# One attend group of eight heads per channel, run one step after its scores

**Trace summary.** How to read it: one execution, slowest core, us unless ns; L and a number is a source line. 1 busy time by engine, 2 the same in 40 slices (tenths; PEclk the granted TensorE clock), 3 DMA queues, 4 the chain that set the end, 5 groups by cost and what they waited for, 6 DMA issues and landing times.

```text
span 1636.9 us, 46269 instructions
## 1 busy us (share of the span) xinstructions
PE 1445.5 (88%) x11952; PEld 1247.4 (76%) x11952; DVE 1178.3 (72%) x4129; ACT 1037.0 (63%) x3303; POOL 987.8 (60%) x1733
## 2 busy tenths in 40 slices
PE   5545899999999999999999999999999999999996
PEld 1204788888887888888888888888888888888885
DVE  3303777777787878777787777777787878777774
ACT  1215666666676676666776676666676667666762
POOL 0002766676666667666666667666666667666662
PEclk8957999999999999999999999999999999999999
DMA  9896677787778777887778777787777777777773
GB/s 350 318 345 137 146 155 155 155 170 148 157 156 169 157 161 151 163 166 155 157 156 171 159 158 153 163 167 152 157 156 170 159 151 154 168 162 157 158 151 55
DMA packets 187239, 276.14 MB, mean 169 GB/s; under 512 B 24144, under 2 KB 126416, under 8 KB 185168
## 3 DMA queue, kind: packets, MB, share of 16 engines
q1 hardware_dynamic: 184672, 272.13, 74.7%
q10 hardware_dynamic: 2544, 3.74, 0.8%
HBM read 122.09 MB, written 19.46 MB: 86 GB/s over the span
## 4 chain that ended last, share of the span: by engine, by line
PE 38%; DMA 23%; POOL 17%; issue 12%; DVE 6%; ACT 2%; SPq 1%; POOLq 1%; ACTq 0%; DVEq 0%
DMA TP<-filters_dram 17%; POOL PR L880 10%; PE T_bank L417 7%; PE C_bank L196 7%; PE C_bank L227 6%; POOL XR L888 5%; DMA pair_sb<-in_pairT 5%; PE A_bank L434 4%; PE C_bank L198 4%; PE C_bank L206 3%; PE S_bank L393 3%; DVE Y L796 2%; PE C_bank L211 2%; POOL TYS L867 2%; ACT U L622 1%
## 5 line engine op out<-in xcount | busy, mean ns | idle before, releaser
L593 ACT ACTIVATE PR<-PR,neg_max 128x256 f32<-128x256 f32 x1024 | 515.8, 510 | 289.7 <-DVE neg_max L742 289.6
L880 POOL TENSOR_SCALAR PR<-PR,inv_sum 128x256 f32<-128x256 f32 x1024 | 498.8, 502 | 173.2 <-DVE inv_sum L751 171.1
L742 DVE CUSTOM_DVE_ANT_0 PR<-S_bank,PB 128x256 f32<-128x256 f32 x1024 | 390.6, 419 | 112.5 <-DMA PB<-pb_dram 66.2
L417 PE MATMUL T_bank<-ident_sb,PR 128*128 128x128 f32 x2048 | 322.3, 280 | 105.0 <-POOL PR L880 98.9
L417 PEld LDWEIGHTS T_bank<-ident_sb,PR 128*128 128x128 f32 x2048 | 225.3, 141 | 168.7 <-issue 128.5
L206 PE MATMUL C_bank<-TYS,US 128*128 128x256 f32 x1152 | 260.8, 316 | 2.9 <-ACT U L622 2.9
L393 PE MATMUL S_bank<-STACK 128*128 128x256 f32 x1024 | 233.5, 310 | 9.3 <-DVE neg_max L742 7.3
L196 PE MATMUL C_bank<-TP,X 128*128 128x256 f32 x768 | 233.3, 386 | 6.5 <-issue 4.7
L607 ACT COPY PT<-T_bank 128x512 f32<-128x512 f32 x384 | 223.5, 582 | 3.1 <-PE T_bank L417 2.9
L593 ACT ACTIVATION_READ_ACCUMULATOR PR<-PR,neg_max 128x1 f32 x1024 | 200.8, 196 | 0.0
L206 PEld LDWEIGHTS C_bank<-TYS,US 128*128 128x128 f32 x1152 | 175.8, 190 | 29.9 <-ACT U L622 29.3
(11 more groups left out here) (64 smaller groups left out, 2492.5 us busy)
## 6 DMA issues: line engine op xcount, KB each, us to landing
STACK<-QKS SPq DMA_DIRECT2D x1016, 128.0 KB, 2.5
TP<-filters_dram SPq DMA_DIRECT2D x192, 256.0 KB, 5.3
pair_sb<-in_pairT SPq DMA_DIRECT2D x16, 2048.0 KB, 9.8
XT<-in_xT SPq DMA_DIRECT2D x64, 256.0 KB, 2.9
XR<-in_x SPq DMA_DIRECT2D x64, 256.0 KB, 6.2
out<-OUT SPq DMA_DIRECT2D x64, 256.0 KB, 5.7
pb_dram<-pb_stage ACTq DMA_DIRECT2D x64, 32.0 KB
W<-in_w SPq DMA_DIRECT2D x4, 256.0 KB, 12.6
```

Of the source, the lines that this page charges most:

```text
L417: last = nc.tensor.transpose(T_bank[h % 2][:, j * L + b * P:j * L + (b + 1) * P], PR[:, h, b, j * P:(j + 1) * P], ident_sb[:, :])
L593: nc.scalar.activation(PR[:, h, b, :], PR[:, h, b, :], ACT.Exp, bias=neg_max[:, h, b:b + 1], scale=-1.0, accum_out=row_sum[:, h, b:b + 1]) ...
L742: nc.vector.tensor_tensor_reduce(out=PR[:, h, b, :], in0=S_bank[h % 2][:, b * L:(b + 1) * L], in1=PB[:, h, b, :], scale=-1.0, scalar=3.0e3 ...
L880: nc.gpsimd.tensor_scalar(PR[:, h, b, :], PR[:, h, b, :], inv_sum[:, h, b:b + 1], 1.0, ALU.mult, ALU.mult).then_inc(norm_done, 1)
```

**Timings so far.**

| what | before |
|---|---|
| median of three runs | 1638.97 us (1635.56 to 1639.71) |
| profiled execution, span | 1636.9 us |
| PE busy | 1445.5 us (88%) |
| DVE busy | 1178.3 us (72%) |
| ACT busy | 1037.0 us (63%) |
| POOL busy | 987.8 us (60%) |
| DMA queue q1, share of 16 engines | 74.7% |
| granted PE clock, 400 to 1300 us | full |

**Reference program.**

```python
# layer 0, per channel n
q = (msa @ Wq + bq).reshape(B, N, L, H, Hd)          # k and v in the same way; H = 8, Hd = 32
scores = jnp.einsum('bnihd,bnjhd->bnhij', q, k) / jnp.sqrt(jnp.float32(Hd))
scores = scores + jnp.transpose(pair @ Wpb + bpb, (0, 3, 1, 2))[:, None]
attn = jax.nn.softmax(scores, axis=-1)
attn_out = jnp.einsum('bnhij,bnjhd->bnihd', attn, v).reshape(B, N, L, D)
x = msa + attn_out @ Wo + bo
x = (x - mu) * jax.lax.rsqrt(var + EPS) * gamma + beta
# layers 1, 2, 3, per channel: k is an outer product of two short filters
y = jnp.fft.irfft2(u_f * k_f, s=(fft_size, fft_size))[..., :L, :L]
out = y + x * bias[:, None, None]
```

**Patch.**

`attend` handles all eight heads at once and stands in step n+1, behind the first side of convolution 0; the semaphore counts follow from that. The order inside the step changes on every engine: on PE `values(n)` comes first, transposes 6 and 7 of the channel before follow one another, and transposes 0 to 5 stand later against their scores. `split`, `split_xt` and `split_toeplitz` are cut into a high and a low half that other work can stand between. On SP the load of the third Toeplitz tile, which waits for the end of the last convolution of the step, comes ahead of the stacks 1, 2 and 3. The arithmetic is unchanged. The parts cut from the diff are the definitions of the halves (the same instructions as before, one per function) and the counts of `av_done`.

```diff
@@ -319,23 +319,32 @@
                     if exists(n) and exists(n + 1):
                         stack(sp, n + 1, c)
+                def next_xt():
+                    if exists(n) and exists(n + 2):
+                        sp.wait_ge(xts_ready, 2 * n + 4)
+                        load_xt(n + 2)
+
+                def next_x():
+                    if exists(n - 1) and exists(n):
+                        sp.wait_ge(res_done, n)
+                        load_x(n)
+
+                def store():
+                    if exists(n - 2):
+                        sp.wait_ge(x_ready, 3 * (n - 2) + 3)
+                        sp.dma_start(out[bass.ds(n - 2, 1), :, :].rearrange("a (b p) d -> p (a b) d", p=P),
+                                     OUT[:, :, :]).then_inc(out_stored, 16)
+
                 next_toeplitz(0)
+                next_x()
+                next_xt()
                 next_stack(0)
+                next_toeplitz(1)
+                next_toeplitz(2)
                 next_stack(1)
-                if exists(n) and exists(n + 2):
-                    sp.wait_ge(xts_ready, 2 * n + 4)
-                    load_xt(n + 2)
                 next_stack(2)
-                next_toeplitz(1)
-                if exists(n - 1) and exists(n):
-                    sp.wait_ge(res_done, n)
-                    load_x(n)
                 next_stack(3)
-                next_toeplitz(2)
-                if exists(n - 2):
-                    sp.wait_ge(x_ready, 3 * (n - 2) + 3)
-                    sp.dma_start(out[bass.ds(n - 2, 1), :, :].rearrange("a (b p) d -> p (a b) d", p=P),
-                                 OUT[:, :, :]).then_inc(out_stored, 16)
+                store()
             over_channels(sp, step)
             sp.wait_ge(out_stored, 16 * N)
...
@@ -418,22 +427,20 @@
                                                    PR[:, h, b, j * P:(j + 1) * P], ident_sb[:, :])
                 last.then_inc(t_done, 1)
-            def attend(n, q):
-                if not exists(n):
-                    return
-                pe.wait_ge(pt_even, 4 * n + (2 * q + 2))
-                pe.wait_ge(pt_odd, 4 * n + (2 * q + 2))
-                if q == 0:
-                    pe.wait_ge(v_ready, n + 1)
-                    wait(pe, res_done, n)
-                else:
-                    pe.wait_ge(ao_low, 2 * n + 1)
-                for j in range(B):
-                    for c in range(4):
-                        h = 4 * q + c
-                        last = nc.tensor.matmul(A_bank[1][32 * c:32 * c + 32, q * L:(q + 1) * L],
-                                                V[:, j, HD * h:HD * (h + 1)], PT[:, h, j, :],
-                                                start=(j == 0), stop=(j == B - 1))
+            def attend(n):
+                if not exists(n):
+                    return
+                pe.wait_ge(pt_even, 4 * n + 4)
+                pe.wait_ge(pt_odd, 4 * n + 4)
+                pe.wait_ge(v_ready, n + 1)
+                wait(pe, res_done, n)
+                for q in range(Q):
+                    for j in range(B):
+                        for c in range(4):
+                            h = 4 * q + c
+                            last = nc.tensor.matmul(A_bank[1][32 * c:32 * c + 32, q * L:(q + 1) * L],
+                                                    V[:, j, HD * h:HD * (h + 1)], PT[:, h, j, :],
+                                                    start=(j == 0), stop=(j == B - 1))
                 last.then_inc(av_done, 1)
             def project_out(n):
...
@@ -492,36 +499,35 @@
             def step(n):
                 early = isinstance(n, int) and n == 0
-                scores(n, 0)
                 if not early:
                     values(n)
+                scores(n, 0)
                 transposes(n - 1, 6)
+                transposes(n - 1, 7)
                 scores(n, 1)
-                transposes(n - 1, 7)
                 conv(n - 2, 0, 0)
+                attend(n - 1)
                 scores(n, 2)
-                attend(n - 1, 1)
-                transposes(n, 0)
+                scores(n, 3)
                 if not early:
                     next_q(n + 1)
-                scores(n, 3)
+                scores(n, 4)
                 conv(n - 2, 0, 1)
+                next_k(n + 1)
+                scores(n, 5)
+                transposes(n, 0)
+                conv(n - 2, 1, 0)
+                scores(n, 6)
                 transposes(n, 1)
-                next_k(n + 1)
-                scores(n, 4)
-                conv(n - 2, 1, 0)
+                project_out(n - 1)
+                conv(n - 2, 1, 1)
                 transposes(n, 2)
-                project_out(n - 1)
-                scores(n, 5)
-                conv(n - 2, 1, 1)
                 transposes(n, 3)
-                scores(n, 6)
-                transposes(n, 4)
                 scores(n, 7)
                 conv(n - 2, 2, 0)
-                attend(n, 0)
+                transposes(n, 4)
+                transposes(n, 5)
                 conv(n - 2, 2, 1)
-                transposes(n, 5)
             over_channels(pe, step)
...
@@ -622,31 +628,30 @@
                 nc.scalar.copy(U[:, :], C_bank[0][:, L:2 * L]).then_inc(u_ready, 1)
             def step(n):
-                exps(n, 0)
                 copy_pt(n - 1, 6)
                 copy_u(n - 2, 0)
+                exps(n, 0)
                 exps(n, 1)
-                exps(n, 2)
+                copy_ao(n - 1, 0)
+                copy_v(n)
                 copy_ao(n - 1, 1)
-                copy_v(n)
-                copy_pt(n, 0)
                 if exists(n + 1):
                     copy_q(n + 1)
+                exps(n, 2)
                 exps(n, 3)
+                exps(n, 4)
                 if exists(n + 1):
                     copy_k(n + 1)
-                exps(n, 4)
                 copy_u(n - 2, 1)
+                copy_pt(n, 0)
+                exps(n, 5)
+                exps(n, 6)
                 copy_pt(n, 2)
-                exps(n, 5)
                 copy_pt(n, 3)
-                exps(n, 6, (0,))
                 copy_u(n - 2, 2)
-                exps(n, 6, (1,))
                 copy_pt(n, 4)
+                copy_pt(n, 5)
                 exps(n, 7)
-                copy_ao(n, 0)
-                copy_pt(n, 5)
             over_channels(act, step)
...
@@ -807,34 +821,36 @@
                                                    ALU.mult, ALU.add).then_inc(x1_ready, 1)
             def step(n):
+                copy_pt(n - 1, 7)
                 maxima(n, 0)
+                maxima(n, 1)
+                image_low(n - 2, 0)
+                maxima(n, 2)
+                maxima(n, 3)
+                maxima(n, 4)
+                inverse(n, 0)
+                inverse(n, 1)
+                image(n - 2, 0)
                 attention_low(n - 1, 0)
-                copy_pt(n - 1, 7)
-                inverse(n, 0)
-                maxima(n, 1)
-                maxima(n, 2)
-                image_low(n - 2, 0)
-                inverse(n, 1)
+                attention_low(n - 1, 1)
                 inverse(n, 2)
-                attention_low(n - 1, 1)
-                maxima(n, 3)
-                image(n - 2, 0)
-                split(n + 1, 0, q_ready)
+                split_high(n + 1, 0, q_ready)
+                maxima(n, 5)
                 inverse(n, 3)
+                split_low(n + 1, 0)
+                maxima(n, 6)
+                image_low(n - 2, 1)
+                split_high(n + 1, 1, k_ready)
+                inverse(n, 4)
                 copy_pt(n, 1)
-                maxima(n, 4)
-                split(n + 1, 1, k_ready)
-                inverse(n, 4)
-                image_low(n - 2, 1)
-                maxima(n, 5)
+                residual(n - 1)
                 image(n - 2, 1)
-                residual(n - 1)
-                maxima(n, 6)
                 inverse(n, 5)
                 statistics(n - 1)
-                image_low(n - 2, 2)
+                split_low(n + 1, 1)
                 maxima(n, 7)
                 inverse(n, 6)
+                image_low(n - 2, 2)
                 centre(n - 1)
                 inverse(n, 7)
                 normalised(n - 1)
...
@@ -897,19 +921,24 @@
             def step(n):
                 normalise(n - 1, 7)
                 if exists(n + 1):
-                    split_xt(n + 1)
+                    split_xt_high(n + 1)
+                toeplitz_high(n - 2, 1)
+                if exists(n + 1):
+                    split_xt_low(n + 1)
                 normalise(n, 0)
-                split_toeplitz(n - 2, 1)
                 normalise(n, 1)
+                toeplitz_low(n - 2, 1)
+                bias_x(n - 1)
                 normalise(n, 2)
-                split_toeplitz(n - 2, 2)
                 normalise(n, 3)
-                split_toeplitz(n - 1, 0)
-                bias_x(n - 1)
                 normalise(n, 4)
+                toeplitz_high(n - 2, 2)
```

(47 more changed lines are left out.)

**Estimate beforehand.** PE was taken to set the pace, busy 279.61 of 300 us, losing one ordering wait per step. The terms summed as 1639 - 86 - 6 + 15 = 1562 us, range 1538 to 1622 us.

**After the run.** Run time went up by 12.3%.

The changed kernel takes 1844.4 us (median of 4 runs, 1841.16 to 1845.19), the kernel before 1637.26 us (4 runs, 1635.33 to 1639.71). The ratio is 1.1232 with a 95% interval of 1.1198 to 1.1266: 12% slower.

A forecast was written before the change was run, and what follows sets the result against it.

The forecast's parts named there:

- The step that failed: At the step's end, stack 1, behind a Toeplitz load, lands about 5 us after it; scores 2 stand at about 6 us.
- 5.26 us for two stacks: Stack DMAs in the profile before: the prediction said two stacks took 5.26 us to land.
- the burst: Stacks 1 to 3 issued together at the step's end; with transpose 7's wait, put at 0.25 us a step, 15 us.
- The strongest way to a slower kernel: Late Toeplitz load and three stacks: PE waits say 2 us a step, about 1675 us; slower had chance 0.12.
- the old wait: Transpose 4 on PE waits for POOL's normalisation of a head, 67.5 us in 48 steps; expected to go.
- its 1.41 us a step: PE's gain from removing the normalisation wait: 1.41 us in about 61 full steps, 86 us.
- The attend group: One attend group on PE in place of two saves a change of shape, perhaps 0.1 us a channel, 6 us.
- The feared wait at transpose 7: Transpose 7 on PE, about 6 us behind scores 7, waits up to 0.4 us while exponential 7 waits on ACT.

The follow-up runs named there:

- the last kernel: Changed kernel with SyncE's order of before, XT's low half right behind its high half, and the keys' low half early: 1617.51 us, ratio 0.9926.

**Why the prediction was wrong.**

The change was forecast at 1562 us, and 1844.4 us was measured.

- **The main cause is one DMA load in SyncE's order.** The change puts the load of Toeplitz tile 2 between stack 0 and stacks 1 to 3. Stack 1 then lands 13.2 us after stack 0 is first issued, and scores 2 wait for it, 4.06 us in the step read; all waits for stacks are 3.88 us a step (160.9 us of the 1100, times a step of 26.54 us). With that one load moved behind stack 3 and all else as changed, the kernel took 1636.67 us, 208 us less, and the ratio to the kernel before was 1.0021 (1.0004 to 1.0037). Four fifths of what the move wins in the step read is landing time (2.57 of 3.25 us), and one fifth is SyncE's own time. With two Toeplitz loads ahead of stack 1 the DMA engines were 86 to 95% busy and moved 80 to 88 GB/s; with one they moved 138 to 170. That the load is the cause is shown by moving it. How it lengthens the landing is read from these rows and was not tried. Its late release, the last convolution of the step, had no part: that had ended 0.7 us before SyncE reached the load.
- **The clock made the wait dearer.** While PE stood still for 4.06 us its granted clock fell, and it was 0.50 (1.2 GHz) from 812 to 818 us; the query projection took 2.76 us, and with tile 2 moved 1.57 us at a clock of 1.00. This is one of the longer stretches: the mean clock of 0.94 makes some 3 us a step at the lower level, an estimate (0.06 times 2 times 26.54 us). Over the loop PE's busy time is 1.01 us a step larger, beside 2.47 us more of idle time. How much of the 1.01 us is the clock was not separated: the kernel with SyncE's old order and XT's two halves together, with five short waits a step, had 22.2 us of busy time a step at a clock of 1.00, against 21.56 us in the kernel before. The prediction had no term for it.
- **The step that failed** was the one that put stack 1 about 5 us after the end of the step, ahead of scores 2 at about 6 us. It landed 10.7 us after the last convolution (802.54 to 813.20 us), and scores 2 were ready for it 6.7 us after. The prediction took "5.26 us for two stacks" as their time to landing. It was SyncE's issuing time, 0.66 us for each of eight DMAs; the landing of the last one is counted from its own issue, 2.5 us at the median of the kernel before. The misreading alone does not explain the miss: one load and four stack DMAs at these prices put the last DMA 2.6 us and its landing some 5.1 us after the step's end, an estimate that is nearly the forecast's number. The term that was mis-sized is the landing in the burst, 7.23 us where the rows of before gave 2.5. The other 0.8 us are issuing, 3.4 us in place of 2.6: the prediction counted one Toeplitz load, and tiles 1 and 2 went out together behind a stack 0 that was itself late.
- **The strongest way to a slower kernel was the right one and priced too low.** The burst of Toeplitz load and stacks was named, with a wait of 2 us a step and 1675 us. The wait was 3.88 us, and 1.01 us of busy time came on top; less the 1.41 us that was won, that is the loss of 3.48 us a step. The chance of a slower kernel was put at 0.12, although the forecast left stack 1 a margin of only 1 us.
- **That the old wait goes was right.** In the page before the transposes waited 98.9 us for POOL's normalisation, and in the page after 6.0 us.
- **That its 1.41 us a step would be won was wrong, apart from the burst.** With tile 2 moved, PE idles 1.50 us a step, as before, of which 1.33 us is for stacks. With the stacks out of the way too (SyncE's old order, XT's halves together, the keys' low half early) it idles 1.37 us, nearly all of it in three other waits, and the time is 1617.51 us, 0.7% faster (ratio 0.9885 to 0.9968), not the 4.7% that was forecast. The gain was counted as if no other wait could take the place of the one that went.
- **The attend group** is small, as said: 1.93 us for eight heads against twice 1.01 to 1.07 us, so 0.1 to 0.2 us a channel where 0.1 was forecast. The feared wait at transpose 7 did not come: with tile 2 moved, PE has no listed wait at any transpose.
- **The changed orders depend on each other.** With SyncE's old order alone put back the kernel took 2097.7 us, worse than the change, because GpSimd's new order makes the next queries wait 6.4 us a step for Toeplitz tile 1. With SyncE's new order alone in the kernel before, it took 2002.63 us.

What stays open: which part of the 0.7% in the last kernel comes from the attend group and which from the order of PE and ScalarE was not tried, nor was tile 2 behind stack 3 together with the early low half, nor any other form of the Toeplitz load.

**What to carry to other kernels.**

An engine that issues DMAs is an in-order engine like the others: list what each entry of its queue waits for and how much it moves, and put no load that is needed later ahead of a transfer that the start of the next step needs. Here the load had nothing left to wait for and still cost 208 us, in the step read mostly by a slower landing of what came behind. Before pricing a reorder, write down for each transfer the release, the issuing time and the landing time with what else is in flight, as three numbers from rows, and give a wait that is removed only the gain up to the next limit. The orders of engines that feed each other are coupled: one engine's whole order put back was slower than either kernel (2097.7 us), while one entry moved gave the loss back (1636.67 us). So try single entries too.

**What the runs showed of the hardware.**

- Issuing one stack DMA, 128 KB to 32 partitions, takes SyncE 0.60 us; issuing one load of 256 KB takes it 0.38 us. Sixteen stack DMAs are some 10 us of issuing in a step of 23 us.
- DMA busy share and bytes moved part ways: around the two Toeplitz loads the 16 engines were 86 to 95% busy at 80 to 88 GB/s, and 1.06 to 1.08 busy at 230 to 256 GB/s once only stacks were left. One Toeplitz load of 256 KB less ahead of stack 1 shortened its landing by 2.57 us, in which some 600 KB would have passed at 236 GB/s, an estimate. Whether the form of the Toeplitz loads is the reason (rows of 1 KB, each 4 bytes behind the last) was not tried.
- While PE stood still for 4.06 us, its granted clock fell to 0.50 and stayed there for some 5 us of the work behind the wait (813 to 818 us). Short waits left it at 1.00: those of 0.53 and 0.75 us in the kernel with tile 2 moved, and five a step of up to 1.3 us, 125 us of the 1100, in the kernel with SyncE's old order and XT's halves together. The Trainium skill, page "Perfetto Trace Analysis", section "Matmul Optimizations", says that the engine scales its power with use and wants matmuls back to back. The traces show the clock and not the power; with these numbers they agree that long gaps cost speed, and add that short ones did not.
